# Graph attention on one core: the softmax over the edges, the row table and the message sums are computed another way

## What was changed

Segment bounds: `project_dense` writes the edges' keys (destination numbers) to a table in device memory. During the scoring VectorE compares neighbours there and writes 0 or -1e30 in bf16, ScalarE sends these to another table and reads them back in the order of the scan, and sums each range's bounds. Softmax: the scores alone are turned, in 14 groups, and the forward scan of a group follows its copy; the ranges' ends go through TensorE transposes and a scan in one partition; the last difference, the transposes back and the exponential go by groups. The node rows for the expansion are one f32 copy instead of three bf16 parts. In the sums the one-hot ring has four places instead of two, GpSimd's five operations of a mix tile become one there and three on VectorE, and the number of the bank to clear is computed in a register. Cut to its core:

```diff
 # front, for each of the 50 node blocks
-            def rest_of_first(t, s, i):        # VectorE: rest = h - part 0
-            def third_part(t, s, i):           # VectorE: part 2 = rest - part 1
+            def keep_rows_here(t, s, i):
+                V.tensor_copy(rows_of(t), by_head(h_ps[s])[:, :, 0:HW]).then_inc(rows_ready, 1)
-            pipeline(dve, NT, [(4, third_part), (0, normalise), (3, rest_of_first)], R)
+            pipeline(dve, NT, [(0, normalise), (3, keep_rows_here)], R)
-            pipeline(act, NT, [(4, second_part), (1, copy_xT), (2, copy_h)], R)     # copy_h: 2 copies
+            pipeline(act, NT, [(1, copy_xT), (2, copy_h)], R)                       # copy_h: 1 copy
 # project_dense
+            for g in range(SG):
+                sp.dma_start(key_rows(g), own[:, 2 * g:2 * g + 2, :]...)
-            for j, field in enumerate((dst_f, own)):     # transposes and copies: dl and keys
+            ...                                          # dl alone
 # score_edges_and_mix
-        onehotT = sb("onehotT", [P, 2, TILES, P], BF16)
+        onehotT = sb("onehotT", [P, 2, TILES, P])
-                        for j in range(3):
-                            last = nc.tensor.matmul(hdst_ps[b][:, e, :], onehotT[...], hparts[..., j, :], ...)
+                        last = nc.tensor.matmul(hdst_ps[b][:, e, :], onehotT[...], hrows[...], start=True, stop=True)
+            def fetch_cuts(q, s, i):                     # ScalarE
+                if q == 32: act.dma_start(cuttab[0:KEYS]..., cut_rows)
+                if q == 44: ...                          # 16 DMAs into cut
+                if q == 64: nc.scalar.activation(cut[:, 1:RL], cut[:, 1:RL], ACT.Copy, accum_out=cuts_within[:])
+            def find_cuts(q, s, i):                      # VectorE, at q == EARLY: 3 operations
 # softmax_numerators, VectorE
-            (7 operations over 7040 or 1 column that make cut and set_back from key)
-            for d in range(2):
-                done(V.tensor_tensor_scan(out, cuts, vals, -FAR, ALU.add, ALU.max))
-                (4 DMAs, one after the other, around a scan of [8, 16])
-                done(V.tensor_tensor_scan(out, cuts, vals, carry[:, d:d + 1], ALU.add, ALU.max))
-            V.scalar_tensor_tensor(out=a, in0=key, scalar=-0.5 * FAR, in1=a, op0=ALU.max, op1=ALU.subtract)
+            for n, (g0, w) in enumerate(groups):
+                dve.wait_ge(copied, n + 1)
+                done(V.tensor_tensor_scan(top[:, lo:hi], cut[:, lo:hi], a[:, lo:hi], ...))
+            (transpose, scan of [1, 128], transpose)
+            done(V.tensor_tensor_scan(top[:], cut[:, 0:RL], a, carry[:, 0:1], ALU.add, ALU.max))
+            done(V.tensor_tensor_scan(most[:, ::-1], *backward, -FAR, ALU.add, ALU.max))
+            (transpose, scan of [1, 128], transpose)
+            done(V.tensor_tensor_scan(most[:, ::-1], *backward, carry[:, 1:2], ALU.add, ALU.max))
+            for g0, w in groups:
+                V.tensor_tensor(a[:, part], most[:, part], a[:, part], ALU.subtract).then_inc(below_ready, 1)
 # softmax_numerators, ScalarE
-            nc.scalar.activation(a, a, ACT.Exp, scale=-1.0).then_inc(exp_ready, 1)
             for n, (g0, w) in enumerate(groups):
-                nc.scalar.copy(by_head(alpha)[:, g0:g0 + w], c.ps[4 + n % 4]...)
+                nc.scalar.activation(by_range[:, g0:g0 + w], c.ps[n % 4]..., ACT.Exp, scale=-1.0)
 # sum_messages
-        onehot = sb("onehot32", [P, 2, TILES, P])
+        onehot = sb("onehot32", [P, R, TILES, P])
-            def finish(t, s, i):                         # GpSimd: 5 operations of [P, 256]
+            def add_bias(t, s, i):                       # GpSimd: 1 operation of [P, 256]
-            pipeline(dve, NQ, [(0, onehots), (0, weigh)], R)
+            pipeline(dve, NQ, [(1, mix_tile(scale_weights), NM), (0, onehots), (1, mix_tile(scale_rows), NM),
+                               (0, weigh), (1, mix_tile(add_rows), NM)], R)
-                mine, after = (load_plan(nc, mybir.EngineType.PE, plan, j, q, SUM_BANKS - 1) for j in (0, 1))
+                mine = load_plan(nc, mybir.EngineType.PE, plan, 0, q, SUM_BANKS - 1)
+                after = [(b + 1) & (SUM_BANKS - 1) for b in mine]
```

More of the change, by code:

```diff
@@ L48 @@
 ATT_EPS = 1e-6
+RANGES = P // HEADS
+RC = 2 * NS // RANGES
+RL = RC * P
+FAR = 1e30
+KEYS = SG * P * 2 * P
+assert RC * RANGES == 2 * NS and RANGES * RL < KEYS
 class Pieces:
@@ L183, in moments, with front @@
     done(V.scalar_tensor_tensor(out=var[:], in0=var[:], scalar=1.0 / D, in1=half[:], op0=ALU.mult, op1=ALU.add))
-def front(nc, c, io, wall, ms, r1, x_all, hparts, htab, xTtab, xntab, wparts, src, dst_i, attr, first_node, blocks,
+def front(nc, c, io, wall, ms, r1, x_all, hrows, htab, xTtab, xntab, wparts, src, dst_i, attr, first_node, blocks,
           block_row, fields_in, attr_in, spare, dl, keys):
@@ L693, in _ @@
             dve.wait_ge(turned, 1)
[L694 to L698, removed]
+            for g in range(SG):
+                n = min(P, NS - g * P)
+                bank = c.ps[g // 2][:, (g % 2) * 2 * P:(g % 2 + 1) * 2 * P]
+                V.tensor_copy(dl[:, g * P:g * P + n, :], bank.rearrange("p (e n) -> p n e", e=2)[:, 0:n, :])
         @block.tensor
@@ L726, in _ @@
             pe.wait_ge(exp_ready, NT)
-            pe.wait_ge(fields_ready, 1)
-            for j, field in enumerate((dst_f, own)):
-                for n in range(2 * SG):
-                    last = nc.tensor.transpose(c.ps[2 * j + n // 4][:, (n % 4) * P:(n % 4 + 1) * P], field[:, n, :],
-                                               c.ident[:])
+            pe.wait_ge(rows_ready, 1)
+            for n in range(2 * SG):
+                last = nc.tensor.transpose(c.ps[n // 4][:, (n % 4) * P:(n % 4 + 1) * P], dst_f[:, n, :], c.ident[:])
             last.then_inc(turned, 1)
@@ L860, in mix_tile, with score_edges_and_mix @@
     return run
-def score_edges_and_mix(nc, c, wparts, hparts, htab, mtab, attr_parts, dlrows, src, block_row, alpha, msg, mix, ksum,
-                        b_out, qtab, xntab, ytab, ss):
+def score_edges_and_mix(nc, c, wparts, hrows, htab, mtab, attr_parts, dlrows, src, block_row, alpha, msg, mix, ksum,
+                        b_out, qtab, xntab, ytab, ss, keytab, key_rows, cuttab, cut_rows, cut, cuts_within):
     with ExitStack() as ctx:
@@ L1027, in keep @@
                         keep_rows(nc, act, n, EARLY, mtab, msg, alpha, rows_in, rows_out, collected)
-            pipeline(act, NQ, [(1, mix_tile(copy_qT), NM), (3, mix_tile(squares), NM), (0, relu), (0, keep)], R,
-                     straight=NQ)
+            def fetch_cuts(q, s, i):
+                if q == 32:
+                    act.wait_ge(cut_step, 3)
+                    act.dma_start(cuttab[0:KEYS].rearrange("(g p n) -> p g n", p=P, n=2 * P), cut_rows
+                                  ).then_inc(cut_stored, 16)
+                if q == 44:
+                    act.wait_ge(cut_stored, 16)
+                    for h in range(HEADS):
+                        rows = cut[h * RANGES:(h + 1) * RANGES, :]
+                        for lo, n in ((0, RL), (RL, 1)):
+                            act.dma_start(rows[:, lo:lo + n],
+                                          cuttab[lo:lo + RANGES * RL].rearrange("(g n) -> g n", g=RANGES)[:, 0:n],
+                                          allow_slow_non_contiguous=True).then_inc(cut_in, 16)
+                if q == 64:
+                    act.wait_ge(cut_in, 16 * 2 * HEADS)
+                    nc.scalar.activation(cut[:, 1:RL], cut[:, 1:RL], ACT.Copy, accum_out=cuts_within[:])
+            pipeline(act, NQ, [(1, mix_tile(copy_qT), NM), (3, mix_tile(squares), NM), (0, relu), (0, keep),
+                               (0, fetch_cuts)], R, straight=NQ)
             for s in range(R):
@@ L1126, in softmax_numerators @@
-        wants_dma, back, back_copied = sem("wants_dma"), sem("turned_back"), sem("back_copied")
-        exp_ready, ordered = sem("num_exp_ready"), sem("ordered")
+        top = sb("top", [P, RL])
+        set_back, set_back_row = sb("set_back", [P, 2]), sb("set_back_row", [1, 2, P])
+        carried, carry = sb("carried", [1, P + 1]), sb("carry", [P, 2])
+        ordered, turned, copied, step_sem = (
+            sem("scores_ordered"), sem("scores_turned"), sem("scores_copied"), sem("softmax_step"))
@@ L1128, in softmax_numerators @@
+        set_back_ready, rows_made, ends_ready, ends_turned = (
+            sem("set_back_ready"), sem("set_back_turned"), sem("ends_ready"), sem("ends_turned"))
+        carried_ready, carry_made = sem("carried_ready"), sem("carry_made")
+        below_ready, back, exp_ready, ms_ready = sem("below_ready"), sem("turned_back"), sem("num_exp_ready"), sem("ms2_ready")
         block = ctx.enter_context(nc.Block())
         groups = [(g0, min(4, RC - g0)) for g0 in range(0, RC, 4)]
-        by_head = lambda x: x.rearrange("p (g t h) -> p t g h", g=RANGES, h=HEADS)
@@ L1132, in softmax_numerators, with _ @@
```

(87 more changed lines are left out.)

200 lines of the change are left out of this document (63 added, 137 removed).

## The program it belongs to

```python
def gnn(x, W, a_src, a_dst, edge_W, edge_b, bias, edge_attr, src, dst):   # 6250 nodes, 100000 edges sorted by dst
    h = (x @ W.T).reshape(n, 8, 32)
    alpha = sum(h[src] * a_src, -1) + sum(h[dst] * a_dst, -1)
    alpha = alpha + sum(relu(edge_attr @ edge_W.T + edge_b) * h[dst], -1)
    alpha = where(alpha >= 0, alpha, 0.2 * alpha)
    ex = exp(alpha - segment_max(alpha, dst)[dst])
    attn = ex / max(segment_sum(ex, dst)[dst], 1e-10)
    return segment_sum(h[src] * attn, dst) + bias
xn = layernorm(x)
h3 = xn + linear_attention(rmsnorm(xn, w1))
x = x + gnn(xn, ...) + h3 + rmsnorm(h3, w2)
x = x + top2_of_8_experts(layernorm(x))
```

## Baseline

| | |
|---|---|
| time, median of 3 runs | 3132.74 us (3130.71 to 3135.72) |
| profiled execution: its own time, its span | 3139.82 us, 3138.1 us |
| granted TensorE clock, mean | 0.872 of full |
| TensorE (PE) busy | 2303.3 us, 73% |
| VectorE (DVE) busy | 1999.7 us, 64% |
| GpSimd (POOL) busy | 1512.4 us, 48% |
| ScalarE (ACT) busy | 915.9 us, 29% |
| DMA | 554.98 MB, 177 GB/s over the span |
| stages, about | `front` to 165 us, `project_dense` to 360, scoring to 1336, softmax to 1517, sums to 2065, routing and experts to the end |

### Profiler output for the unedited kernel

One profiled execution on the slowest core, in us unless ns is written; L12 is line 12 of the kernel. 1 busy time (PEld: TensorE's weight loads), 2 busy tenths in 40 slices (PEclk: granted clock), 3 DMA queues, 4 the chain that ended last, 5 costly groups with the idle time before them and its releaser, 6 DMA issues. The chain is left out here.

```text
span 3138.1 us, 50711 instructions
## 1 busy us (share of the span) xinstructions
PE 2303.3 (73%) x11434; PEld 1634.3 (52%) x11435; DVE 1999.7 (64%) x4171; ACT 915.9 (29%) x2062; POOL 1512.4 (48%) x1386
## 2 busy tenths in 40 slices
PE   2789576776766666510498999954199999999997
PEld 1455354554544454310366666644167766777765
DVE  6554687887888887565699988878233334433333
ACT  5645233333333333220233333321011111111111
POOL 4177477777777777400666666307511111111111
PEclk9999688888788888765699999975599999999999
DMA  6678688888888888800387778758422222222221
GB/s 166 234 257 300 200 279 279 265 285 280 271 278 281 272 284 264 174 0 0 135 270 266 263 267 268 244 178 297 152 39 33 34 34 34 34 33 32 34 34 24
DMA packets 258529, 554.98 MB, mean 177 GB/s; under 512 B 44986, under 2 KB 177639, under 8 KB 230166
## 3 DMA queue, kind: packets, MB, share of 16 engines
q1 hardware_dynamic: 179014, 286.04, 28.5%
q0 software_dynamic: 63600, 149.18, 19.4%
q10 hardware_dynamic: 15840, 118.95, 9.4%
HBM read 357.58 MB, written 196.42 MB: 177 GB/s over the span
## 5 line engine op out<-in xcount | busy, mean ns | idle before, releaser
L537 POOL DMA_INDIRECT msg<-htab,big x880 | 845.7, 961 | 368.4 <-issue 264.8
L1811 POOL DMA_INDIRECT out<-big,node x105 | 163.2, 1554 | 708.8 <-DVE big L1916 701.6
L974 PE MATMUL banks<-big,onehotT 128*128 x2640 | 455.6, 319 | 64.5 <-DVE eprod L1055 63.7
L1376 PE MATMUL banks<-msg,onehot 128*128 128x264 f32 x1760 | 467.6, 398 | 0.0
L1055 DVE TENSOR_TENSOR eprod<-banks,enc 128x528 f32<-128x528 f32 x440 | 306.1, 706 | 191.4 <-ACT enc L1009 90.3
L967 PE MATMUL banks<-wparts,att_cols 128*128 128x264 bf16 x880 | 202.4, 318 | 260.6 <-ACT enc L1009 242.1
L1864 PE MATMUL banks<-w,big 128*128 x1680 | 381.6, 381 | 2.4 <-DVE big L1907 2.4
L1842 PE MATMUL banks<-big 128*128 x840 | 380.3, 596 | 0.4 <-issue 0.3
L1009 ACT ACTIVATE enc<-banks 128x528 f32<-128x528 f32 x440 | 267.8, 609 | 377.9 <-PE banks L967 292.8
L974 PEld LDWEIGHTS banks<-big,onehotT 128*128 128x128 bf16 x2640 | 286.2, 112 | 166.3 <-issue 81.7
L1864 PEld LDWEIGHTS banks<-w,big 128*128 128x128 f32 x1680 | 320.8, 191 | 90.3 <-issue 52.3
(11 more groups left out here) (328 smaller groups left out, 2851.0 us busy)
## 6 DMA issues: line engine op xcount, KB each, us to landing
mtab<-msg ACTq DMA_DIRECT2D x110, 1056.0 KB, 5.6
msg<-mtab SPq DMA_DIRECT2D x110, 1056.0 KB, 5.1
dl_all<-dlrows SPq DMA_DIRECT2D x110, 256.0 KB, 4.6
msg<-htab,big POOLq DMA_INDIRECT x880, 4.2
big<-xs SPq DMA_DIRECT2D x105, 132.5 KB, 2.1
big<-in_w1t SPq DMA_DIRECT2D x8, 1024.0 KB, 11.4
w<-in_w2t SPq DMA_DIRECT2D x8, 1024.0 KB, 12.4
att_cols<-attr_parts SPq DMA_DIRECT2D x330, 24.0 KB
```

The source lines that it names most:

```text
L537: nc.gpsimd.indirect_dma_start(msg[:, slot, k, :], None, htab, bass.IndirectOffsetOnAxis(ap=src[:, q * QUAD + k // 2, k % 2:k % 2 + 1], ax ...
L974: last = nc.tensor.matmul(hdst_ps[b][:, e, :], onehotT[:, s % 2, 2 * k + e, :], hparts[:, bass.ds(blk[k], 1), j, :].rearrange("p o n -> p ...
L1376: last = nc.tensor.matmul(bank(mine[k]), onehot[:, s % 2, 2 * k + e, :], msg[:, s, 2 * k + e, :], start=False, stop=(e == 1), skip_group_c ...
```

## Expected

Stages follow one another and were priced alone: VectorE's chain bounds softmax, the VectorE-ScalarE loop front, GpSimd's gathers scoring, TensorE nearly the sums. 3133 - 98 - 17 + 2 - 30 = 2990 us, 8 times in 10 between 2955 and 3028.

## Timing with the edit

New time over old: 0.9652, so faster.

The changed kernel takes 3025.68 us (median of 4 runs, 3019.27 to 3033.21), the kernel before beside it 3134.23 us (4 runs): a ratio of 0.9652, 95% interval 0.9637 to 0.9667, or 109 us less. The profiled executions span 3018.8 and 3138.1 us, 119 us apart; the table takes them to pieces. The stage borders are starts of single instructions: the first gathers of the dense stage and of the scoring, the first ordering copy, the memset that opens the sums and the one that opens the routing.

What follows compares the result with a forecast made beforehand.

Steps and rivals of the forecast that it cites:

- dense stage: Dense stage, between front and scoring: 1 us less at its end.
- four larger terms: Whole kernel: softmax 98 us less, front with the dense stage's end 17 less, scoring 2 more, sums 30 less.
- its chain: Softmax, 178 us to 80: VectorE's 47 us before the first scan, four 14.8 us scans, four pairs of DMA waits, tail.
- The first part of the softmax: Softmax start: first scan runs beside ScalarE's 28 group copies of about 0.6 us, some 19 us together.
- The end of the softmax: Softmax after the last scan: the grouped tail takes about 11 us.
- the loop between VectorE and ScalarE: Front: handing three parts to and fro makes 1.88 us a block; without it TensorE limits near 1.5, 16 us less.
- the gathers' pace: Scoring: GpSimd's gathers at 1.25 us each, 10 us a quad, set the pace; TensorE and VectorE stay below 10.
- the drain behind the last gather: End of scoring: 2 us more, put down for the drain.
- the way to a slower kernel that the forecast named: Scoring: f32 expansion at half clock with the mix tile pushes a quad from 10 to 12 us; 3176 us, chance 0.02.
- the deeper ring of one-hots: Sums: with the emptier GpSimd brings a quad from 4.8 to about 4.5 us, 30 us less over 110.
- the emptier GpSimd: Sums: weighing takes 1.53 us beside a busy GpSimd; relief and deeper ring together give 30 us.
- 43 us of idle time in 450: Sums: TensorE is near its pace, idle 43 of 450 us before its clears, mostly for VectorE's weighing.

## Afterwards

### Why the prediction was right on the whole, and where it missed

The forecast was 2990 us within 2955 to 3028, faster; measured were 3025.68 us, ratio 0.9652 (0.9637 to 0.9667). Direction and range held, but the gain is 109 us instead of the 143 forecast, near the edge of the range, and each of its four larger terms was too kind.

**The softmax is the main cause, and its chain was read rightly.** It fell from 178.5 to 88.7 us in the profiled executions, 89.8 of 119 us. The largest part are the two carries, which pass the ranges' ends on between two scans; they took 23.4 and 23.0 us through four DMAs in a row each and take 1.5 us each through TensorE, where the forecast had 2.5. With the carries alone put back to DMA, in the new one-partition layout, the kernel took 3051.89 us, 26 more. The other 17 us of the carries go, by the two traces, with that layout, in which the DMAs back take 3.2 us instead of 10.6; no run changed it alone. With the first scan made in one piece after the copies the kernel took 3041.07 us and the softmax 12.0 us more, so the hidden scan is shown too. The 23 us of making the cuts, now done during the scoring, are read from the two traces alone.

**The first part of the softmax was sized too short.** The forecast gave ScalarE's 28 copies about 0.6 us each, 19 us together with the scans beside them; it took 24.2 us. The 0.6 us fit the contiguous copies out of PSUM (0.58 us). The ordering copies read their input in another order than before, each column 440 words from the last, and take 1.13 to 1.21 us for 512 columns, where the one copy before took 6.06 us for 7040. By the column it is about 1.8 ns against 0.86, as a copy of 384 columns took 0.98 us beside one of 512 in 1.21. They took as long without the scans beside them. The Trainium skill, page "SBUF — State Buffer", section "Door 1: The DMA port swizzle (why `[64,N]` ≈ `[32,N]`)", states that accesses which leave a 16-byte line of SBUF pay a penalty; the two orders here, runs of eight neighbours of 32 bytes against single words, agree with it.

**The end of the softmax was sized too short.** Forecast about 11 us, measured 16.9: the 14 exponentials that read PSUM and write by ranges took 13.48 us together, 0.96 each. The forecast did not take its 11 us apart; 14 copies at the 0.6 us that it gave a copy make 8.4, so the scattered exponential is the term that was too small.

**In front the loop between VectorE and ScalarE went, but TensorE was not the next limit.** The forecast was 1.5 us for each of the 50 node blocks instead of 1.88, and 16 us less (these figures make 18.6 over 49 blocks). It became 1.74 us (23 blocks in 40 us), over all blocks 1.75 from 1.98, and 10 us less. TensorE was busy 34.5 of the 40 us, the 1.5 us a block of the forecast, but it was kept waiting: VectorE waited 20.1 us for the store of the normalised rows and ScalarE 18.2 us for that of the transposed ones. By these waits the ring of stores sets the pace, which no run tested, and nothing in the forecast looked at it.

**That scoring goes at the gathers' pace was right, that the pace would stay was wrong.** The forecast had VectorE and TensorE with room below the 10 us of a quad of eight tiles and priced only the drain behind the last gather, at 2 us; that took 1.6 more (36.3 from 34.7). TensorE did fit (688 of 980 us busy, from 642), and the way to a slower kernel that the forecast named, TensorE stretching a quad to 12 us, did not come. But the gathers' own time grew: 744 of them kept GpSimd busy 718.7 instead of 710.3 us, and scoring took 10.0 us more. With the f32 node rows alone on the kernel before, the scoring took 12.4 us more while front took 10.1 us less, and the whole kernel did not change (1.0008, interval 0.9997 to 1.0019): this part of the change pays for itself and no more. What holds the gathers is VectorE's write of the f32 one-hot, 0.75 us long where the bf16 one was 0.48. In the changed kernel 77 gathers take over 1 us instead of 0.95, and 76 of them end at a fixed distance behind the end of such a write: 0.81 us where the gather began inside the write, 0.12 us where the write fell into the gather. The 0.81 us stayed with writes of 0.48, 0.67 and 0.75 us. The long gathers exceed 0.95 us by 14.7 us in all and did so by 6.1 before, and this growth is the whole of GpSimd's. The Trainium skill, page "SBUF — State Buffer", section "Who interferes with whom", states a rule for such meetings: a `tensor_scalar` of VectorE that runs in a 2-port mode takes, for its whole length, a port pair that GpSimd needs to write the descriptors of its DMAs. The distances to the write's end, 0.81 and 0.12 us, agree with it. A second one-hot write a quad did not add to the loss, 944.6 us from first to last gather as against 944.1. By the trace that is because the writes met the gathers at other points: of 108 gathers that began inside a write 42 did so too far behind its start, mostly about 0.6 us, for the wait to cost anything. So the f32 rows are shown as the cause of the longer scoring, and the one-hot's write as the place of the loss; no run made the one-hot in bf16 beside f32 rows.

**In the sums the size was near by luck and the reason wrong.** The forecast took 30 us (0.3 us a quad over 110 quads, which make 33) for the deeper ring of one-hots and the emptier GpSimd. From the first one-hot to the last weighing it was 30.2 us (533.8 to 503.6), of which 5 went again in a longer drain, so the stage gained 25.1. Two places in the ring instead of four cost 4.4 us of this stretch and gave 5.2 back in the drain (7.9 instead of 13.1 us), so the ring is worth nothing to the stage or to the kernel (ratio 0.9647 against 0.9652). GpSimd's five operations put back cost 3.9 us (0.9644). With TensorE's four saved register loads put back the stretch took 527.2 us and the kernel 3049.95 us, 24 more. The forecast had read TensorE's 43 us of idle time in 450 as waits for the weighing, because the profile put 35.8 of them down to VectorE. But in the trace of the kernel before the weighing that a quad needed had ended at least 1.33 us ahead of TensorE's start, in all of the 50 such gaps among 100 quads. The missing term is the register loads, worth some 24 us; of the two that were priced the emptier GpSimd is worth about 4 us and the ring nothing. VectorE's weighing did go from 1.52 us before to 1.33, and to 1.65 with GpSimd's work back; the Trainium skill states on the same page, "SBUF — State Buffer", section "Who interferes with whom", that a VectorE instruction with two SBUF inputs contends with a GpSimd instruction that reads SBUF, and these three times agree; it hardly mattered to a stage that TensorE paces.

The gain fell short of the forecast by 34 us of 143. In the profiled executions, where the gain is 119 us, the miss is made up of softmax 8, scoring 8, front 6 and sums 5, less 3 of the dense stage. The other 11 us lie between the profiled executions and the medians: that of the kernel before took 5.6 us more than the median of its runs, that of the changed kernel 5.1 us less.

### What to carry to other kernels

A serial chain of small steps between long instructions is where to look first: four dependent DMAs that moved a few hundred numbers cost 23 us, two transposes and a short scan 1.5, and even as DMAs they took 9 us less in the kernel whose values stood in one partition. Where a loop loads registers on the engine that paces it, count the loads: four of them cost 0.21 us a turn, though the profile files the gap under "issue" or under the wait that stood next. Before a wait is priced by its releaser, look in the timeline when that instruction ended. A deeper ring can give in the drain what it saves in the loop, so hold the stage against the stage. Before pricing a smaller operation by a row, check that the row has the same order of access, and after taking a loop out of a pipeline ask for its next limit among the DMA rings too, not only among engines.

### What the runs showed of the hardware

- A gather of GpSimd (0.95 us by itself) that began inside VectorE's one-hot write, 0.1 us or more behind its start, ended 0.81 to 0.82 us after the end of the write, whether this took 0.48, 0.67 or 0.75 us, unless it had begun so late that its own 0.95 us ended later; 18 of the changed kernel's gathers, into which such a write fell, ended 0.12 us after it.
- Four register loads fewer a quad on TensorE's queue saved 0.21 us a quad (503.6 against 527.2 us over 110), at the same busy time.
- A copy on ScalarE of 512 f32 columns from SBUF took 1.13 to 1.21 us when every column lay 440 words from the last, about 1.8 ns a column; in runs of eight neighbours one of 7040 columns took 6.06 us, 0.86 ns a column.
- A scan of 7040 columns took 14.8 to 14.9 us with bounds in bf16 as with bounds in f32, forward and backward; in pieces of 512 it took 1.2 to 1.3 us each, 17.7 us in all from 14 pieces.
- One f32 product with an f32 one-hot in place of three bf16 ones raised TensorE's busy time in scoring from 641.8 to 687.6 us, while its mean granted clock there rose from 0.83 to 0.87.
